# A clear of 1024 columns on POOL behind each batch's scatters

## The diff under test

Behind the four scatters of each batch POOL waits for its own earlier operations and then sets the first 1024 columns of `diag` (2 batches x 2 tiles x 2 experts x 128, fp32, on 128 partitions) to zero. These columns are written by VectorE much later, and nobody reads the zeros. There are 32 such clears.

```diff
@@ block.gpsimd @@
+            rest = diag[:, 0:2]
+
             def scatter(b):
                 pool.wait_ge(s_pos, b + 1)
                 own_wait(pool, s_own_pool)
...
             for b in range(NB):
                 scatter(b)
+                pg.settle()
+                pg.did(pool.memset(rest, 0.0))
                 if b == NB0:
                     second_pads()
```

## The computation

```python
x = _layernorm(x + attn(x))          # causal attention in each batch, (32, 256, 128)
logits = _ln(xf, router_ln_scale, router_ln_bias) @ router_w.T + router_b   # 8192 tokens, 8 experts
topw, topi = jax.lax.top_k(softmax(logits), 2)
topw = topw / sum(topw)
gates = zeros((T, E)).at[arange(T)[:, None], topi].set(topw)
def expert(ls, lb, W1, B1, W2, B2):
    h = gelu(_ln(xf, ls, lb) @ W1.T + B1)       # 128 -> 512
    return h @ W2.T + B2                        # 512 -> 128
out = einsum('te,etd->td', gates, vmap(expert)(...))
x = _layernorm(x + out)
```

## Where the time went without the edit

| what | value |
|---|---|
| time, median of 3 runs | 446.16 us (445.76 to 446.37) |
| the profiled execution: its time, its span | 447.01 us, 445.2 us |
| PE busy | 419.7 us, 94% of the span |
| DVE busy | 266.4 us, 60% |
| ACT busy | 334.3 us, 75% |
| POOL busy | 280.7 us, 63%, 335 instructions |
| POOL's 128 scatters of attention | 123.0 us, 961 ns each |
| POOL's 135 scatters of results | 130.8 us, 969 ns each; 2.5 us from issue to landing |
| the chain that ended last, by engine | PE 64%, POOL 12%, issue 8%, DVE 6%, DMA 4% |

### One profiled run, no edit

One profiled execution on the slowest core, in us unless ns is written; L12 is line 12 of the kernel. 1 busy time (PEld: TensorE's weight loads), 2 busy tenths in 40 slices (PEclk: granted clock), 3 DMA queues, 4 the chain that ended last, 5 costly groups with the idle time before them and its releaser, 6 DMA issues.

```text
span 445.2 us, 14296 instructions
## 1 busy us (share of the span) xinstructions
PE 419.7 (94%) x3465; PEld 394.9 (89%) x3465; DVE 266.4 (60%) x1544; ACT 334.3 (75%) x876; POOL 280.7 (63%) x335
## 2 busy tenths in 40 slices
PE   8989799999998499999899999999999999999983
PEld 7958677899897399999899999999999999999783
DVE  1455777899999635333347743333335887788244
ACT  2136677988888677788688888888888899898626
POOL 5002577777777777777777777775555667567721
PEclk9999999999999699999999999999999999999998
DMA  9999111111111333333333333333235566565295
GB/s 234 332 415 327 44 51 56 54 53 57 57 57 53 81 91 86 92 101 106 99 91 92 92 91 83 90 91 80 75 96 142 150 169 171 149 175 146 64 308 153
DMA packets 59951, 55.12 MB, mean 124 GB/s; under 512 B 8243, under 2 KB 52147, under 8 KB 59875
## 3 DMA queue, kind: packets, MB, share of 16 engines
q1 hardware_dynamic: 51088, 35.91, 29.2%
q0 software_dynamic: 8416, 17.51, 11.8%
q10 hardware_dynamic: 370, 0.80, 0.6%
HBM read 31.42 MB, written 22.77 MB: 122 GB/s over the span
## 4 chain that ended last, share of the span: by engine, by line
PE 64%; POOL 12%; issue 8%; DVE 6%; DMA 4%; ACT 3%; SPq 2%; DVEq 1%; ACTq 0%; POOLq 0%
PE bank L893 22%; PE bank L903 21%; POOL queue L611 9%; PE bank L704 3%; PE bank L886 3%; POOL ybuf L624 2%; PE bank L758 2%; PE bank L934 2%; PE bank L695 2%; DVE x_all L1580 1%; PE bank L788 1%; PE bank L744 1%; DMA x_all<-x 1%; DMA w1T<-ybuf 1%; DMA xT<-queue 1%
## 5 line engine op out<-in xcount | busy, mean ns | idle before, releaser
L624 POOL DMA_INDIRECT ybuf<-xT,yrow x135 | 130.8, 969 | 67.6 <-issue 27.8
L611 POOL DMA_INDIRECT queue<-x_all,pos_i x128 | 123.0, 961 | 58.0 <-issue 35.1
L893 PE MATMUL bank<-xT 128*128 128x128 f32 x1080 | 145.7, 278 | 0.0
L903 PE MATMUL bank<-w2T,xT 128*128 x1080 | 143.3, 276 | 0.0
L893 PEld LDWEIGHTS bank<-xT 128*128 128x128 f32 x1080 | 132.9, 194 | 0.0
L903 PEld LDWEIGHTS bank<-w2T,xT 128*128 128x128 f32 x1080 | 132.1, 193 | 0.1
L949 ACT ACTIVATE xT<-w1T,zero_col 128x512 f32 x135 | 97.3, 721 | 35.9 <-issue 29.2
L1515 DVE TENSOR_TENSOR xT<-bank,b_bc 128x128 f32<-128x128 f32 x135 | 39.3, 291 | 103.1 <-PE bank L903 95.2
L1069 ACT ACTIVATE xT<-bank 128x512 f32<-128x512 f32 x135 | 78.1, 579 | 1.7 <-PE bank L893 1.7
L949 ACT ACTIVATE xT<-bank,one_col 128x128 f32<-128x128 f32 x135 | 49.3, 365 | 9.7 <-PE bank L886 5.5
L1522 DVE TENSOR_SCALAR xT<-xT 128x128 f32<-128x128 f32 x135 | 47.3, 350 | 13.4 <-DMA xT<-queue 12.6
(11 more groups left out here) (251 smaller groups left out, 668.7 us busy)
## 6 DMA issues: line engine op xcount, KB each, us to landing
xT<-queue SPq DMA_DIRECT2D x135, 66.0 KB
w1r<-ybuf SPq DMA_DIRECT2D x24, 256.0 KB, 3.1
x_all<-x SPq DMA_DIRECT2D x16, 256.0 KB, 6.1
xT<-x_t SPq DMA_DIRECT2D x8, 512.0 KB, 9.7
out<-x_all SPq DMA_DIRECT2D x32, 128.0 KB
ybuf<-xT,yrow POOLq DMA_INDIRECT x135, 2.5
w1r<-w_t SPq DMA_DIRECT2D x8, 256.0 KB, 6.1
w2T<-w_t SPq DMA_DIRECT2D x8, 256.0 KB, 11.4
```

Source lines behind the costliest of these rows:

```text
L611: pool.indirect_dma_start(out=queue, out_offset=bass.IndirectOffsetOnAxis(pos_i[:, b, t, c:c + 1], 0), in_=x_all[:, b * TPB + t, DATA:DATA ...
L624: pool.indirect_dma_start(out=ybuf, out_offset=bass.IndirectOffsetOnAxis(yrow[:, j % IR:j % IR + 1], 0), in_=ysb[:, q, :], in_offset=None) ...
L893: last = mm(bank[2 + s][:, h * P:(h + 1) * P], w1c[:, (q - 1) % XR, h * P:(h + 1) * P], xgT[:, s, :], start=True, stop=True)
L903: last = mm(bank[4 + s][:, 0:P], hs[:, s, h, :], w2T[:, bass.ds(e, 1), h, :].rearrange("p a d -> p (a d)"), start=(h == 0), stop=(h == HC ...
```

## Expected

The prediction took POOL to bound the kernel where the change acts, with the end TensorE's. It summed 16.4 + 8.7 - 1.5 + 2 = 25.6 us of loss on 446.2 us, forecasting 471.7 us, range 466.5 to 477.0 us.

## Timing with the edit

The edit cost 4.0% of the run time.

| what | before | after |
|---|---|---|
| time, median (lowest to highest) | 446.36 us of 10 runs (445.65 to 448.21) | 464.42 us of 9 runs (462.83 to 466.56) |
| ratio, 95% interval | | 1.0405 [1.038, 1.043] |
| the profiled execution: its time, its span | 447.01 us, 445.2 us | 463.56 us, 461.8 us |
| PE busy | 419.7 us | 420.2 us |
| POOL busy | 280.7 us | 312.3 us |

TensorE does the same work in the same busy time, so all of the loss is in waits.

A forecast was written before the change was run, and what follows sets the result against it.

The forecast's parts named there:

- first term: Expert stage's gate, the 80th scatter: 19 clears ahead of it move it by 18 x 0.95 - 0.67 = 16.4 us.
- second term: Ring of results: 13 clears after the gate add 12.4 us, less 3.7 us of slack; 8.7 us comes through.
- The gate's term: The 80th scatter, gate of the expert stage, moves by 18 x 0.95 - 0.67 = 16.4 us.
- the first clear, said to be free: Batch 1: the first clear fits into the 3.42 us for which its scatters wait for DVE.
- a clear that hides partly in the gaps: Alternative for POOL's scatters: a clear partly hidden in their gaps gives 469 us; a dearer one was called likelier.
- a clear of 1.1 us: Dearer alternative, called likelier: beside a busy VectorE a clear takes 1.1 us, giving about 476 us.
- the slack of the ring: 32 result slots: tile 0's scatter lands at 211.8 us, TensorE feels it at 216.44 us; 3.7 us of slack.
- 1.5 us swallowed: Result ring: its stall should swallow about 1.5 us that tiles 32 and 33 lose now.
- 2 us of slower clock: TensorE at the ring's stall: the clock falls as at the first tiles, about 2 us more.
- The strongest way to no loss: A scatter's 0.96 us are a queue wait the clear fills; time stays 446.2 us; chance of within 0.2%: 0.02.

## Afterwards

### Why the prediction was wrong

It forecast 471.7 us, 466.5 to 477.0 us; the time was 464.42 us. The direction and its first term, a later start of the expert stage, held; its second term, a stall of the result slots, did not.

**The main cause of the loss is the delay of the gate of the expert stage**, the 80th scatter of attention, which its first tiles need. POOL's scatters of attention follow each other without a wait from batch 3 on, so each clear delays all scatters behind it, and the expert stage can't begin before the 80th has landed. That scatter started 14.98 us later, and TensorE's idle time ahead of its first tile grew from 5.60 to 17.50 us; the first tile began 14.87 us later, as TensorE's last matmuls of attention were 3.0 us late as well, inside that wait. With only the 19 clears that stand ahead of that scatter the kernel took 462.11 us, 1.033 times the kernel before; with only the 13 behind it 449.40 us, 1.004 times. It is the pause that costs, not the data written: with a power over three elements a partition in place of each clear it took 463.08 us, 1.034 times.

**The gate's term was nearly right, by two misses that cancel in part.** The prediction had 18 x 0.95 - 0.67 = 16.4 us; measured were 14.98 us. A clear costs POOL's sequence 0.83 us, not its own length, as it begins where the scatter ends and leaves a gap of 0.16 us in place of 0.30. That is 2.2 us less. And the first clear, said to be free because POOL waits there anyhow, held a cast of VectorE for 0.98 us in place of 0.16; all that stands behind it on VectorE came later, the next addresses too, and batch 1's scatters by 0.74 us (by 0.10 us with the powers, which held nothing). 0.74 + 18 x 0.83 - 0.67 = 15.0 us. The prediction had named a clear that hides partly in the gaps, at 469 us, and held a clear of 1.1 us likelier; it took 0.97 us and hid 0.14 us, and the 469 us were still too high, because the next term was in them.

**The step that failed is the slack of the ring**, the 32 slots that hold the tiles' results until POOL has scattered them. The prediction said that VectorE needs tile 0's landing before it goes past tile 32, that TensorE feels this at 216.44 us, that the slack is 3.7 us, and that 8.7 us of the later clears come through. None came. The prediction named no operation of VectorE that has to wait. It isn't the computation of tile 32's row addresses, for those have 64 slots and wait for nothing; it is the eviction of tile 32, four steps later in VectorE's program, at 223.00 us, and TensorE feels that only at tile 34's second multiplications. The landing, too, was put 1.0 us too late: it comes 2.4 us after the scatter's start, at 210.8 us, not 211.8 us. So the eviction had 12.2 us of slack before. Its landing then came 26.09 us later and the eviction itself 15.95 us: 2.1 us of slack were left. With two clears behind each of the last 13 batches and none before, POOL fell 25.12 us behind with TensorE on time, and TensorE stood still for 10.81 us: 14 us of slack, and the kernel took 461.55 us. The row that would have told it was in the trace of before, a releaser: the eviction at 223.00 us waited for TensorE's matmuls.

**The ring isn't the tightest wait for POOL.** Behind its ninth result scatter POOL computes gates that VectorE needs ahead of tile 40; the prediction didn't name them. They were ready 10.25 us early before and 0.25 us early with the clears. With the powers, and with two clears behind each of the last 13 batches, VectorE waited 2.00 and 2.15 us for them; TensorE's tile 41 was 15.9 and 14.0 us late then, where POOL's first result scatter was 26.94 and 25.12 us late: 11.0 and 11.1 us between them. So some 11 us of POOL's delay are free and the rest comes through; with all 32 clears POOL was 10.1 us later than TensorE's tile 41, which is inside, with 0.25 us to spare on VectorE.

**With the stall went the two terms that hung on it**, 1.5 us swallowed and 2 us of slower clock. At the gate the clock cost nothing new: the first matmuls ran at half the speed before and after, eight in 1.91 and 1.92 us, although the idle time ahead of them had tripled. Where the stall did come, with two clears behind each of the last 13 batches, two sets of matmuls at half the speed cost 1.8 us, near the 2 us of the prediction: that term was well sized for a stall that wasn't there.

**What the prediction left out is 1.0 to 1.2 us behind the gate.** Clears hold VectorE's operations to their own end. Two of these reached TensorE: the normalisation of tile 1 (1.07 us in place of 0.35) and one of the small operations for the second table of tiles (1.34 us in place of 0.15). By tile 11 TensorE was 17.0 us late where the gate was 15.0 us late. At tiles 31 and 32, where TensorE had waited 1.02 us before and waited 0.42 us now, 1.0 us of it came back; tile 41 was 16.0 us late and tile 126 16.2 us. With the 13 later clears alone the kernel is slower by 0.13 to 0.59 per cent. With two clears behind each of these batches the normalisations were held as much (422 ns), and tile 11 was no later than the gate: what a collision costs hangs on where it falls. The Trainium skill, page "SBUF — State Buffer", section "Who interferes with whom", says that VectorE's casts and tensor-scalar operations can use the port pair that GpSimd uses, and that whoever has it keeps it for a whole instruction; by that rule, the trace agrees: a cast that began 0.01 us after a clear ended with it, 0.98 us long. The operation of 1.34 us fits it less well: it had begun 0.33 us ahead of its clear, while POOL was at a scatter, and takes 0.15 us alone; why it was held is open.

The measured sum is 15.0 us at the gate, 1.2 us from there to tile 126 and 0.4 us behind it: 16.6 us, the difference of the two spans. The last 0.4 us aren't shown to be the clears': with only the 19 clears ahead of the gate 0.5 us comes at the same place. The medians differ by 18.1 us. The executions with clears spread over 3.7 us and the profiled one is among their fastest; why some take longer is open. The strongest way to no loss, that a scatter's 0.96 us are a wait which the clear would fill, did not happen: the scatters behind a clear are as long as the others.

### What to carry to other kernels

Where an engine works through a queue without a gap, every instruction put into it moves everything behind it, even where its result is needed by nobody; ask what is the first thing that another engine waits for in that queue. For a ring, don't count slots from the nearest operation that touches it: find every wait for that queue in the program, those beside the ring too, and then its releaser in the profile. If that is the compute engine, the ring has slack, and the slack runs up to that wait and not to where the slot's tile begins. And a pause in a busy stream costs its length less the part of the gap that it hides.

### What the runs showed of the hardware

An instruction of POOL can lengthen one of VectorE's that has nothing to do with it, and the profile shows the held one as long and not as waiting: a cast of two columns took 0.98 us beside a clear of 0.96 us, and the normalisation of a tile 430 ns on average in place of 350. A power over three elements, 0.89 us long, left it at 349 ns. A clear between two scatters shortened the gap behind it from 0.30 to 0.16 us, while behind the power the gap was 0.20 us and the next scatter 1.03 in place of 0.96 us long.
